# Float32 queries and keys turned by VectorE, and the scores of four heads in four row tiles of TensorE

## The chip, the core and the metric

The kernel runs on one core of one Trainium2 chip. Its time is the device time of one execution in microseconds (us), given as the median of several runs. A profiled execution has a span, from its first to its last instruction, and a time of its own a little longer than that.

## What is computed

One decoder layer on x of 8 sequences x 512 tokens x 256 numbers, all float32: self-attention with 16 heads of 16 numbers, cross-attention of one head with a bias matrix, and a mixture of 8 experts of which each token takes two. Cut to what matters:

```python
Q, K, V = x @ wq + bq, x @ wk + bk, x @ wv + bv
# reshape(B * H, S, D) of (8, 512, 256): a "head" is 32 consecutive tokens, 16 numbers x 512 rows
scores = einsum('bqd,bkd->bqk', Q, K) / sqrt(16)
ctx = einsum('bqk,bkd->bqd', softmax(scores), V)
x = layernorm(x + layernorm(ctx @ wo + bo + x) * gamma + beta)
x = layernorm(x + cross_attention(x, ctx_1024, fside))
x = layernorm(x + experts(x))
```

Since the reshape doesn't transpose, a head is the 512 rows of 16 numbers that 32 tokens make, so a tile of 128 tokens holds four whole heads. For each head the scores are 512 x 512.

## The kernel before

The work up to the experts goes by units of 128 tokens, 32 of them. Each engine's program is written out by hand, with its semaphores, as a software pipeline: `iteration` handles seven stages of seven different units at once (`LEADS`: front, the projections; peak, the maxima of the scores' rows; row, the maxima turned into a row; soft, the exponentials; attn, the output; cross, the cross-attention; route, the choice of experts). An iteration has 16 steps k, and every engine goes through the steps in order. The seven iterations at either end are written out, the 24 between are a loop of six turns of four. After that come 71 tiles of expert work (`run_tiles`), and a last layer norm.

In step k TensorE issues one score matmul for the maxima (tile `pm`, L759) and one for the exponentials (`pe`, L767), each into one of two banks, k % 2. Then come the sums of values (`pv`, L778, at k = 2 and 10), and then `side(k)`: the matmuls of the other stages. VectorE goes through `prompt(k)`, the reduction of the maxima (L1154, which frees bank k % 2 of `pm`), and `side(k)`. ScalarE goes through `side(k)`, then the exponential (L935, which frees the bank of `pe`). Before TensorE may write score k it must see the reduction or the exponential of k - 2.

The scores need float32. Before, each float32 query and key is split in three bf16 parts, and the parts are put side by side (`xq`, `xk`: ScalarE's copies at k = 3 and 6, VectorE's work at k = 5, 6, 9), so that a contraction of 96 rows (99 with the maxima's three parts) in one bf16 matmul gives the sum of the six products that count. TensorE turns those stacks with 32 bf16 transposes (L718, `STACKS`, k = 8, 11, 12, 13), ScalarE copies them out (`stack_evac`, L837) to `qs` and `ks`.

Semaphores: `s_red` counts reductions, `s_exp` exponentials, `s_q32` the projections with their bias.

Of the kernel before, what the change touches and what calls it, by code (L numbers as in the profile page):

```python
# [14 lines left out]
P = 128  # L15
# [12 lines left out]
TERMS = 6  # L28
KROWS = TERMS * D
VW = D + 1  # L30
OW = 32
NE = 8
# [61 lines left out]
def build_decoder(nc, a, out):  # L94

    ctx = ExitStack()
    with ctx:
# [45 lines left out]
        prob = carve(NJ * HEADS * S)  # L143
        vs = carve(4 * HEADS * NJ * VW).rearrange("p (u h w) -> p u h w", u=4, h=HEADS)
        carve(HEADS * NJ * S // 2 - 4 * HEADS * NJ * VW)
        qs = [carve(HEADS * S // 2).bitcast(BF16) for _ in range(4)]
# [3 lines left out]
        q32 = carve(3 * E, arena1)  # L150
        xq = carve(G * TERMS * D // 2, arena1).bitcast(BF16).rearrange("p (g a d) -> p g a d", g=G, a=TERMS)
        xk = carve(G * TERMS * D // 2, arena1).bitcast(BF16).rearrange("p (g a d) -> p g a d", g=G, a=TERMS)
# [3 lines left out]
        carve(4 * ET * FF - carved["b_arena1"], arena1)  # L156
        ks = [carve(HEADS * S // 2, arena1).bitcast(BF16) for _ in range(4)]
# [11 lines left out]
        xm = sb("xm", [P, 3, 16], BF16)  # L169
        xmr = sb("xmr", [P, 2, 16], F32)  # L170
        mrow = sb("mrow", [P, P], BF16)
# [77 lines left out]
        mrow_t = pv[:, 1, 0:P // 2].bitcast(BF16)  # L249
# [14 lines left out]
        s_h = sem("high_parts")  # L264
        s_r = sem("first_rest")
        s_m = sem("middle_parts")
        s_rep = sem("parts_replicated")
        s_tr = sem("stack_transposed")
        s_stk = sem("stack_written")
# [3 lines left out]
        s_xm = sem("max_parts")  # L273
# [89 lines left out]
        NCONST = 16  # L363

        STACKS = [8, 11, 12, 13]
        SUMS = {10: (0, 1), 2: (2, 3)}
# [42 lines left out]
        def _(sp):  # L409
# [16 lines left out]
            def iteration(st_, _):  # L426
# [12 lines left out]
                if u.real():  # L439
                    sp.wait_ge(s_mrow, at(u.n + 1))  # L440
                    for t in range(3):
                        sp.dma_start(qs[u.r][KROWS + t:KROWS + t + 1, :].rearrange("o (m q) -> o m q", q=P),
                                     mrow[16 * t:16 * t + 16, :]).then_inc(s_mr[u.r], 16)
                u = st_["front"]
                if u.real():
                    sp.wait_ge(s_q32, at(2 * u.n + 2))
                    sp.nop(nofuse=True)
                    if not (u.among_first(4)):
                        sp.wait_ge(s_pv, at(4 * u.n - 12))
# [13 lines left out]
            def with_weights(st_, entry):  # L463
# [3 lines left out]
                if not soft.fixed():  # L467
                    return
                if soft.off == UNITS - 3:
                    sp.wait_ge(s_vt, UNITS)  # L470
                    sp.wait_ge(s_tr, 4 * UNITS)
                    for g in range(4):
                        sp.wait_ge(s_vs[g], 256 * UNITS // 4)
                    load_w1(0, 1, 2, 3)
                if soft.off == UNITS - 2:
                    sp.wait_ge(s_mxq, 16 * UNITS)
                    sp.wait_ge(s_qkt, 16 * (UNITS - 2))
                    load_w1(4)
                    load_w2(6)
                if soft.off == UNITS - 1:  # L480
                    sp.wait_ge(s_pv, 4 * UNITS - 3)
                    load_w2(0)
                    sp.wait_ge(s_pv, 4 * UNITS - 2)
                    load_w2(1)
                    sp.wait_ge(s_qkt, 16 * UNITS)
                    load_w1(5)
                    load_w2(7)
                if soft.off == UNITS:
                    sp.wait_ge(s_pv, 4 * UNITS - 1)
                    load_w2(2)  # L490
# [41 lines left out]
        def _(pool):  # L532
            for t, v in ((identf, 0.0), (identb, 0.0), (before, 1.0), (onesb, 1.0), (half, -0.5)):
                pool.memset(t[:], v).then_inc(s_k, 1)
            pool.memset(xv[:, :, D:VW], 1.0).then_inc(s_k, 1)
            pool.memset(pad[:], 0.0).then_inc(s_k, 1)
# [77 lines left out]
        def _(pe):  # L614
# [10 lines left out]
            def side(k, st_):  # L625
# [28 lines left out]
                if k == 7 and row.real():  # L654
                    if attn.real():
                        pe.wait_ge(s_c, at(attn.n + 1))
                    pe.wait_ge(s_xm, at(4 * row.n + 4))
                    pe.nop(nofuse=True)
                    nc.tensor.transpose(mrow_t[0:48, :], xm[:].rearrange("p a b -> p (a b)"), identb[:]).then_inc(s_mt, 1)
# [50 lines left out]
                if k in STACKS and front.real():  # L710
                    n, z = STACKS.index(k), k % 2
                    if n % 2 == 0:
                        pe.wait_ge(s_rep, at(2 * front.n + 1 + n // 2))
                    bank(z, s_stk, 4 * front.n + n + 1)
                    for t in range(8):
                        g = 8 * (n % 2) + t
                        group = 4 * (g % 4) + g // 4
                        last = nc.tensor.transpose(zb(z)[0:KROWS, t * P:t * P + P], (xq if n < 2 else xk)[:, group].rearrange("p a d -> p (a d)"),  # L718
                                                   identb[:])
                    last.then_inc(s_tr, 1)  # L720
# [23 lines left out]

            def iteration(st_, entry):
# [5 lines left out]
                for k in range(16):  # L751
                    hh, j = divmod(k, NJ)
                    q0 = hh * S
                    if peak.real():
                        if k == 0:
                            pe.wait_ge(s_stk, at(4 * peak.n + 4))
                        if not (peak.first() and k < 2):
                            pe.wait_ge(s_red, at(16 * peak.n + k - 1))
                        nc.tensor.matmul(pm[:, k % 2, :], qs[peak.r][0:KROWS, q0 + j * P:q0 + j * P + P],  # L759
                                         ks[peak.r][0:KROWS, q0:q0 + S], start=True, stop=True).then_inc(s_mxq, 1)  # L760
                    if soft.real():
                        if k == 0:
                            pe.wait_ge(s_mr[soft.r], at(48 * soft.b + 48))
                        if not (soft.first() and k < 2):
                            pe.wait_ge(s_exp, at(16 * soft.n + k - 1))
                        j4, h4 = divmod(k, HEADS)
                        nc.tensor.matmul(pe_[:, k % 2, :], ks[soft.r][0:KROWS + 3, h4 * S + j4 * P:h4 * S + j4 * P + P],  # L767
                                         qs[soft.r][0:KROWS + 3, h4 * S:h4 * S + S], start=True, stop=True).then_inc(s_qkt, 1)
                    u = soft if k >= 6 else st_["attn"]
                    if k in SUMS and u.real():  # L770
                        pe.wait_ge(s_exp, at(16 * u.n + 4 * SUMS[k][1] + 4))
# [4 lines left out]
                        for jj in SUMS[k]:  # L776
                            for h in range(HEADS):
                                last = nc.tensor.matmul(osum[OW * h:OW * h + VW, :], vs[:, u.r, h, jj * VW:jj * VW + VW],  # L778
                                                        prob[:, (jj * HEADS + h) * S:(jj * HEADS + h + 1) * S],
                                                        start=jj == 0, stop=jj == NJ - 1)  # L780
                            last.then_inc(s_pv, 1)
# [46 lines left out]
        def _(act):  # L828
            act.wait_ge(s_k, NCONST)

            def stack_evac(n, front, z):

                dst = (qs if n < 2 else ks)[front.r]
                h = n % 2
                act.wait_ge(s_tr, at(4 * front.n + n + 1))
                o = dst[0:KROWS, :].rearrange("p (h g s) -> p g h s", h=HEADS, g=G)[:, 8 * h:8 * h + 8]
                act.activation(o, zb(z)[0:KROWS, :].rearrange("p (g h s) -> p g h s", g=8, h=HEADS), ACT.Copy).then_inc(s_stk, 1)  # L837

            def side(k, st_):
                front, peak, row, attn = st_["front"], st_["peak"], st_["row"], st_["attn"]  # L840
                cross, route = st_["cross"], st_["route"]
                if k == 4 and attn.real():
                    act.wait_ge(s_pv, at(4 * attn.n + 4))
# [3 lines left out]
                if k == 7 and row.real():  # L847
                    act.wait_ge(s_mt, at(row.n + 1))
                    if not row.first():
                        act.wait_ge(s_mr[row.plus(-1).r], at(48 * row.plus(-1).b + 48))  # L850
                    act.activation(mrow[0:48, :], mrow_t[0:48, :], ACT.Copy).then_inc(s_mrow, 1)
# [3 lines left out]
                if k == 3 and front.real():  # L855
                    act.wait_ge(s_q32, at(2 * front.n + 1))
                    if not front.first():
                        act.wait_ge(s_tr, at(4 * front.n))
                    act.activation(xq[:, :, 0, :], q32[:, 0:E].rearrange("p (g d) -> p g d", g=G), ACT.Copy)
                    act.activation(xk[:, :, 0, :], q32[:, E:2 * E].rearrange("p (g d) -> p g d", g=G), ACT.Copy).then_inc(s_h, 1)  # L860
# [5 lines left out]
                if k == 6 and front.real():  # L866
                    act.wait_ge(s_r, at(front.n + 1))
                    act.activation(xq[:, :, 3, :], q32[:, 0:E].rearrange("p (g d) -> p g d", g=G), ACT.Copy)
# [444 lines left out]
```

## Time and profile before

| | |
|---|---|
| median of 3 runs | 1506.27 us (1505.92 to 1508.42) |
| the profiled execution | 1507.75 us, of it the span 1506.0 us |
| TensorE busy in the span | 1374.2 us (91%), granted clock 0.963 on average |
| VectorE, ScalarE, GpSimd busy | 921.2, 767.7, 335.0 us |
| first projection (L632) of unit 0 | at 11.11 us |
| experts' matmuls (L807) | from 951.25 us on |

In the rows below, PE is TensorE's matmuls, PEld its weight loads, DVE is VectorE, ACT ScalarE, SPq the queue of DMAs that SyncE issues. A matmul of float32 stands as two MATMUL rows.

### The profile page before, as it was taken

To read this page: it belongs to the slowest core of one execution; us is meant where nothing else is said; L and a number is where in the kernel's file an instruction comes from. 1 tells how busy PE (TensorE), PEld (TensorE's weight loads), DVE (VectorE), ACT (ScalarE), POOL (GpSimd) and SP (SyncE) were. 2 spreads that over 40 slices of the span, in tenths; PEclk is the share of its full clock that TensorE was granted. 3 is DMA by queue.
4 is the path that set the end of the run, shared out by engine and by line. 5 is a ranking of instruction groups with operands and counts; after the bars stand their busy time and mean duration, and the time that the engine had idled before them with its cause. 6 is when DMAs were issued, how large, how long until landed. Compare 5 with 4: busy or idle time off the path is not lost.

```text
span 1506.0 us, 33301 instructions
## 1 busy us (share of the span) xinstructions
PE 1374.2 (91%) x8766; PEld 969.9 (64%) x8767; DVE 921.2 (61%) x2889; ACT 767.7 (51%) x1867; POOL 335.0 (22%) x333
## 2 busy tenths in 40 slices
PE   4899999998999999998999885799999999999990
PEld 2445555555554554555555443799999999999980
DVE  5777887887787887887888744333333333333325
ACT  2477676675675775766767661233333333333322
POOL 1001212112112121121121222333222322222222
PEclk8999999999999999999999997899999999999995
DMA  6111212112112111121121264222222222222216
GB/s 192 32 43 29 63 34 58 39 35 59 36 36 58 36 46 51 33 60 36 35 62 27 66 265 162 65 42 36 38 35 35 37 37 37 37 35 35 38 22 226
DMA packets 81970, 88.40 MB, mean 59 GB/s; under 512 B 35360, under 2 KB 70432, under 8 KB 79712
## 3 DMA queue, kind: packets, MB, share of 16 engines
q1 hardware_dynamic: 68112, 68.46, 15.4%
q0 software_dynamic: 13776, 19.09, 7.5%
q14 instruction: 61, 0.50, 0.1%
q8 instruction: 21, 0.34, 0.1%
HBM read 55.17 MB, written 27.47 MB: 55 GB/s over the span
## 4 chain that ended last, share of the span: by engine, by line
PE 75%; ACT 9%; DVE 6%; issue 6%; DMA 1%; SPq 1%; ACTq 0%; POOL 0%; DVEq 0%; POOLq 0%
PE p_pv L820 16%; PE p_pm L807 9%; PE p_pe L807 8%; PE p_pv L778 8%; PE p_pm L759 4%; PE p_pe L767 4%; PE p_pz L685 4%; PE p_pz L737 3%; PE p_pz L632 3%; ACT b_arena L935 3%; ACT b_arena L837 3%; PE p_pz L637 2%; PE p_pz L678 2%; PE p_pz L708 2%; DVE b_nmx L1154 2%
## 5 line engine op out<-in xcount | busy, mean ns | idle before, releaser
L1154 DVE TENSOR_REDUCE b_nmx<-p_pm 128x1 f32<-128x512 f32 x512 | 345.7, 686 | 58.2 <-PE p_pm L759 57.8
L935 ACT ACTIVATE b_arena<-p_pe 128x512 f32<-128x512 f32 x512 | 309.6, 608 | 85.4 <-PE p_pe L767 84.6
L820 PE MATMUL p_pv<-b_arena,b_kx 128*128 x1136 | 256.8, 379 | 0.0
L820 PEld LDWEIGHTS p_pv<-b_arena,b_kx 128*128 128x128 f32 x1136 | 210.8, 191 | 25.4
L603 POOL DMA_INDIRECT sums<-b_vx,b_kept x71 | 142.5, 2007 | 356.9 <-DVE b_vx L1226 321.3
L1226 DVE SCALAR_TENSOR_TENSOR b_vx<-p_pv,b_kept,b_bw 128x256 f32<-128x256 f32 x71 | 34.3, 484 | 305.8 <-PE p_pv L820 222.8
L759 PE MATMUL p_pm<-b_arena 96*128 96x512 bf16 x512 | 198.3, 387 | 14.1 <-DVE b_nmx L1154 10.1
L767 PE MATMUL p_pe<-b_arena 99*128 99x512 bf16 x512 | 196.4, 385 | 7.8 <-ACT b_arena L935 5.3
L554 POOL TENSOR_TENSOR b_rs<-b_ve,b_half 128x1 f32<-128x1 f32 x96 | 59.4, 619 | 582.5 <-DVE b_ve L988 581.8
L952 ACT ACTIVATE b_kx<-p_pm,b_b 128x128 f32<-128x128 f32 x288 | 82.0, 368 | 173.6 <-PE p_pm L807 173.6
L952 ACT ACTIVATE b_kx<-p_pe,b_b 128x128 f32<-128x128 f32 x280 | 79.8, 368 | 169.9 <-PE p_pe L807 169.9
L807 PE MATMUL p_pm<-b_x1t,b_arenaf 128*128 128x128 f32 x1152 | 135.8, 277 | 0.0
L837 ACT ACTIVATE b_arena<-p_pz 96x1024 bf16<-96x1024 bf16 x128 | 131.7, 1032 | 7.8 <-PE p_pz L718 7.8
L807 PEld LDWEIGHTS p_pm<-b_x1t,b_arenaf 128*128 128x128 f32 x1152 | 132.9, 194 | 0.1
L807 PE MATMUL p_pe<-b_x2t,b_arenaf 128*128 128x128 f32 x1120 | 130.8, 275 | 0.0
L778 PE MATMUL p_pv<-b_arena 128*17 128x512 f32 x1024 | 127.7, 618 | 0.7 <-ACT b_arena L935 0.7
L807 PEld LDWEIGHTS p_pe<-b_x2t,b_arenaf 128*128 128x128 f32 x1120 | 127.8, 192 | 0.0
L1208 DVE COPY b_arenaf<-b_arena 128x2048 f32 x71 | 87.4, 1231 | 40.8 <-issue 36.5
L767 PEld LDWEIGHTS p_pe<-b_arena 99*128 99x128 bf16 x512 | 50.8, 99 | 64.9 <-ACT b_arena L935 39.0
L718 PEld LDWEIGHTS p_pz<-b_identb,b_arena 128*96 128x96 bf16 x1024 | 72.0, 127 | 30.0 <-ACT b_arena L837 9.4
L718 PE MATMUL p_pz<-b_identb,b_arena 128*96 128x128 bf16 x1024 | 81.8, 225 | 5.2 <-DVE b_arena L1089 4.8
L577 POOL DMA_INDIRECT sorted_x<-b_pl,b_slot x64 | 65.2, 1018 | 90.3 <-DVE b_pl L1134 80.6
(166 smaller groups left out, 1858.4 us busy)
## 6 DMA issues: line engine op xcount, KB each, us to landing
b_arena<-in_w SPq DMA_DIRECT2D x16, 1024.0 KB, 9.3
b_xg<-sorted_x SPq DMA_DIRECT2D x71, 129.0 KB, 2.1
b_arena<-b_arena SPq DMA_DIRECT2D x512, 8.5 KB
b_phi<-in_phi SPq DMA_DIRECT2D x32, 256.0 KB, 3.3
b_arena<-in_xt SPq DMA_DIRECT2D x32, 128.0 KB, 2.4
b_arena<-in_ct SPq DMA_DIRECT2D x32, 128.0 KB, 2.6
b_xin<-in_x SPq DMA_DIRECT2D x32, 128.0 KB, 2.7
sums<-b_pl SPq DMA_DIRECT2D x32, 128.0 KB, 1.7
```

Of the source, the lines that this page charges most:

```text
L603: pool.indirect_dma_start(sums, bass.IndirectOffsetOnAxis(ap=kept[:, t.r, 1:2].bitcast(U32), axis=0), yo[:, t.r % 2, :], None, bounds_chec ...
L718: last = nc.tensor.transpose(zb(z)[0:KROWS, t * P:t * P + P], (xq if n < 2 else xk)[:, group].rearrange("p a d -> p (a d)"), identb[:])
L759: nc.tensor.matmul(pm[:, k % 2, :], qs[peak.r][0:KROWS, q0 + j * P:q0 + j * P + P], ks[peak.r][0:KROWS, q0:q0 + S], start=True, stop=True) ...
L767: nc.tensor.matmul(pe_[:, k % 2, :], ks[soft.r][0:KROWS + 3, h4 * S + j4 * P:h4 * S + j4 * P + P], qs[soft.r][0:KROWS + 3, h4 * S:h4 * S + ...
L778: last = nc.tensor.matmul(osum[OW * h:OW * h + VW, :], vs[:, u.r, h, jj * VW:jj * VW + VW], prob[:, (jj * HEADS + h) * S:(jj * HEADS + h + ...
L807: last = nc.tensor.matmul(hbank[:, c // 4, (c % 4) * P:(c % 4) * P + P], w1f[:, t.r % 2, e * FF + c * P:e * FF + c * P + P], xT[:, e, :], ...
L820: last = nc.tensor.matmul(pv[:, o.r % 2, 0:E], hidden[o.r % 2][:, c * P:c * P + P], arena2[:, bass.ds(expert * (FC * E) + c * E, E)], star ...
L837: act.activation(o, zb(z)[0:KROWS, :].rearrange("p (g h s) -> p g h s", g=8, h=HEADS), ACT.Copy).then_inc(s_stk, 1)
L935: act.activation(prob[:, c0:c0 + S], pe_[:, k % 2, :], ACT.Exp, scale=0.25).then_inc(s_exp, 1)
L952: last = act.activation(hidden[t.r % 2][:, c * P:c * P + P], (pm, pe_)[t.r % 2][:, c // 4, (c % 4) * P:(c % 4) * P + P], ACT.Gelu, bias=b1 ...
L1154: dve.tensor_reduce(nmx[:, peak.r % 2, k:k + 1], pm[:, k % 2, :], AX.X, ALU.max, negate=True).then_inc(s_red, 1)
L1208: dve.tensor_copy(w1f[:, n.r % 2, :], w1[:, bass.ds(expert * (ET * FF), ET * FF)]).then_inc(s_fw, 1)
```

## The change

The stacks go away. Queries and keys stay float32: VectorE adds the bias in two instructions and writes 16 numbers in every 32 columns of a tile `qk`, whose other columns hold zeros (for the keys also a one). At k = 3 it turns all of it in two transposes of 32 x 32 blocks (`dve.transpose`), after which head h of the unit lies on partitions 32h to 32h + 15. The negated maxima go as a 17th row beside the queries, now by four DMAs of float32 in place of three of bf16.

The score matmuls are now float32 with a contraction of 16 rows (17 for the exponentials), each in one of four row tiles of 32 rows. They are issued in groups of four: in even steps, scores k and k + 1 of both kinds, before the step's other work. In odd steps there are none. The exponentials' heads are moved by two, so that the four are in different row tiles and banks. Each still waits for the reduction or exponential of two steps earlier. ScalarE now does the exponential of step k ahead of `side(k)`. The sums of values stand at k = 2 (two blocks), 10 and 12 (one each). More expert weights fit into the freed space, so five of the 16 loads are made in the first four iterations, one at a time, in place of three at the start, and VectorE's four fills of `ks` at the start are gone.

```diff
-        qs = [carve(HEADS * S // 2).bitcast(BF16) for _ in range(4)]
+        qt, kt = zip(*[(carve(S), carve(S)) for _ in range(4)])
...
-        STACKS = [8, 11, 12, 13]
-        SUMS = {10: (0, 1), 2: (2, 3)}
+        SUMS = {10: (0,), 12: (1,), 2: (2, 3)}
...
+            def scores(k, peak, soft):
+
+                j, h = divmod(k, HEADS)
+                if peak.real():
+                    if k == 0:
+                        pe.wait_ge(s_qkt_t, at(peak.n + 1))
+                    if not (peak.first() and k < 2):
+                        pe.wait_ge(s_red, at(16 * peak.n + k - 1))
+                    r0 = RT * h
+                    nc.tensor.matmul(pm[:, k % 2, :], qt[peak.r][r0:r0 + D, j * P:j * P + P], kt[peak.r][r0:r0 + D, :],
+                                     start=True, stop=True).then_inc(s_mxq, 1)
+                if soft.real():
+                    if k == 0:
+                        pe.wait_ge(s_mr[soft.r], at(64 * soft.b + 64))
+                    if not (soft.first() and k < 2):
+                        pe.wait_ge(s_exp, at(16 * soft.n + k - 1))
+                    r0 = RT * ((h + 2) % HEADS)
+                    nc.tensor.matmul(pe_[:, k % 2, :], kt[soft.r][r0:r0 + D + 1, j * P:j * P + P], qt[soft.r][r0:r0 + D + 1, :],
+                                     start=True, stop=True).then_inc(s_qkt, 1)
...
                 for k in range(16):
...
+                    if k % 2 == 0:
+                        scores(k, peak, soft)
+                        scores(k + 1, peak, soft)
...
-                    dve.tensor_tensor(q32[:, 0:2 * E], pz[:, 0, :], bqkv[:, 0:2 * E], ALU.add).then_inc(s_q32, 1)
+                    for t in range(2):
+                        o = qk[:, G * t:G * t + G, 0:D].rearrange("p (j g) d -> p g j d", j=NJ)
+                        x, y = (v.rearrange("p (g j d) -> p g j d", j=NJ, d=D) for v in (pz[:, 0, t * E:t * E + E], bqkv[:, t * E:t * E + E]))
+                        last = dve.tensor_tensor(o, x, y, ALU.add)
+                    last.then_inc(s_q32, 1)
...
+                if k == 3 and front.real():
+                    dve.wait_ge(s_q32, at(2 * front.n + 1))
+                    if not front.among_first(4):
+                        dve.wait_ge(s_qkt, at(16 * front.n - 48))
+                    for t, dst in ((0, qt), (1, kt)):
+                        last = dve.transpose(dst[front.r], qk[:, G * t:G * t + G, :].rearrange("p a w -> p (a w)"))
+                    last.then_inc(s_qkt_t, 1)
```

On TensorE, in the steps k = 8 and 9 of one iteration, before the change (L703 are the router's logits, L708 the output projection, L718 a stack's transposes; in square brackets the semaphores waited for):

```order
L759 MATMUL p_pm<-b_arena 128x512 [waits s_max_reduced]
L765 REGISTER_ALU
L767 MATMUL p_pe<-b_arena 128x512 [waits s_exp_written]
L697 REGISTER_ALU [waits s_x2t_written]
L703 MATMUL p_pv<-b_rw,b_x2t 128x8 [waits s_max_row_written]
L703 MATMUL p_pv<-b_rw,b_x2t 128x8
L622 REGISTER_ALU [waits s_parts_replicated]
L718 MATMUL p_pz<-b_identb,b_arena 96x128 [waits s_cross_max]
L718 MATMUL p_pz<-b_identb,b_arena 96x128 x7
L758 REGISTER_ALU
L759 MATMUL p_pm<-b_arena 128x512 [waits s_max_reduced]
```

And the same place now (the router's logits are L687, the output projection L692):

```order
L727 MATMUL p_pm<-b_arena 128x512 [waits s_max_reduced]
L733 REGISTER_ALU
L735 MATMUL p_pe<-b_arena 128x512 [waits s_exp_written]
L725 REGISTER_ALU
L727 MATMUL p_pm<-b_arena 128x512 [waits s_max_reduced]
L733 REGISTER_ALU
L735 MATMUL p_pe<-b_arena 128x512 [waits s_exp_written]
L681 REGISTER_ALU [waits s_x2t_written]
L687 MATMUL p_pv<-b_rw,b_x2t 128x8 [waits s_max_row_written]
L687 MATMUL p_pv<-b_rw,b_x2t 128x8
L692 MATMUL p_pz<-b_arenaf,b_cxt 128x256 [waits s_context_t_written]
```

The scores of k = 9, which stood behind the logits, now stand ahead of them, and both side works follow one another up to the group of k = 10 and 11.

On VectorE, at the start of an iteration of the changed kernel, steps k = 0 to 3 (L1095 are the reductions of scores 0, 1, 2 and 3; the two adds are L983, the two transposes L1031):

```order
L1095 TENSOR_REDUCE b_nmx<-p_pm 128x1 [waits s_max_scores]
L983 TENSOR_TENSOR b_arena<-p_pz,b_arena 128x4x4x16 [waits s_proj_qk_done]
L983 TENSOR_TENSOR b_arena<-p_pz,b_arena 128x4x4x16
L1095 TENSOR_REDUCE b_nmx<-p_pm 128x1 [waits s_max_scores]
L990 TENSOR_TENSOR b_arena<-p_pz,b_arena 128x16x16 [waits s_values_moved2,s_proj_v_done]
L999 TENSOR_SCALAR b_pl<-b_y,b_mv,b_rs 128x256 [waits s_rows_scattered1,s_x2_stored1,s_rstd5]
L1095 TENSOR_REDUCE b_nmx<-p_pm 128x1 [waits s_max_scores] x2
L1031 STREAM_TRANSPOSE b_arena<-b_arena 128x512 [waits s_exp_scores,s_q32_written]
L1031 STREAM_TRANSPOSE b_arena<-b_arena 128x512
```

VectorE's own order of reductions and of work that waits for TensorE's side work is the same as before: the adds that wait for the projection stand ahead of the reduction of score 1.

## Rows read from the trace of the kernel before

**Rows 1.** The page: busy times, the chain by engine, one group (last: busy, mean ns).

```profile
PE 1374.2 (91%) x8766; PEld 969.9 (64%) x8767; DVE 921.2 (61%) x2889; ACT 767.7 (51%) x1867; POOL 335.0 (22%) x333
...
PE 75%; ACT 9%; DVE 6%; issue 6%; DMA 1%; SPq 1%; ACTq 0%; POOL 0%; DVEq 0%; POOLq 0%
...
L807 PEld LDWEIGHTS p_pm<-b_x1t,b_arenaf 128*128 128x128 f32 x1152 | 132.9, 194 | 0.1
```

**Rows 2.** Busy times in one iteration: us, PE, PEld, DVE, ACT, POOL, PEclk, DMA, GB/s.

```profile
400.90:427.00 26.10, 25.70 (x164) 14.82 (x163) 22.10 (x74) 18.46 (x40) 5.23 (x8) 1.00 0.17 46
```

**Rows 3.** Timeline of TensorE over that iteration: start us, duration us.

```profile
401.32 1.88 PE L632 MATMUL p_pz<-b_arena 128*128 128x512 f32 x4
...
403.48 1.06 PE L637 MATMUL p_pz<-b_arena 128*128 128x256 f32 x4
404.37 0.38 PE L759 MATMUL p_pm<-b_arena 96*128 96x512 bf16 x1
404.59 0.38 PE L767 MATMUL p_pe<-b_arena 99*128 99x512 bf16 x1
404.90 1.91 PE L778 MATMUL p_pv<-b_arena 128*17 128x512 f32 x16
406.74 0.44 PE L643 MATMUL p_pz<-b_identf,b_x 128*128 128x128 f32 x2
407.01 0.38 PE L759 MATMUL p_pm<-b_arena 96*128 96x512 bf16 x1
...
411.92 1.88 PE L685 MATMUL p_pz<-b_kx,b_qxt 128*128 x4
...
413.86 0.38 PE L767 MATMUL p_pe<-b_arena 99*128 99x512 bf16 x1
...
414.80 0.38 PE L759 MATMUL p_pm<-b_arena 96*128 96x512 bf16 x1
...
415.24 0.51 PE L703 MATMUL p_pv<-b_rw,b_x2t 128*128 128x8 f32 x4
...
421.60 0.61 PE L718 MATMUL p_pz<-b_identb,b_arena 128*96 128x128 bf16 x8
...
423.87 1.99 PE L737 MATMUL p_pz<-b_vx,b_arenaf 128*128 x8
...
427.44 1.88 PE L632 MATMUL p_pz<-b_arena 128*128 128x512 f32 x4
```

**Rows 4.** Timeline of VectorE in the same iteration.

```profile
400.61 0.48 DVE L1065 SCALAR_TENSOR_TENSOR b_y<-p_pz,b_sum,b_x 128x256 f32<-128x256 f32 x1
401.01 0.68 DVE L1154 TENSOR_REDUCE b_nmx<-p_pm 128x1 f32<-128x512 f32 x1
...
405.38 0.41 DVE L1030 TENSOR_TENSOR b_arena<-p_pz,b_arena 128x256 f32<-128x256 f32 x1
...
413.98 0.69 DVE L1054 CUSTOM_DVE_ANT_0 b_arenaf<-p_pz,b_arenaf 128x512 f32<-128x512 f32 x1 [0.71 <-PE p_pz L685]
...
414.81 1.29 DVE L1154 TENSOR_REDUCE b_nmx<-p_pm 128x1 f32<-128x512 f32 x2
416.02 0.15 DVE L1097 COPY b_lg<-p_pv 128x8 f32<-128x8 f32 x1
...
417.58 0.69 DVE L1154 TENSOR_REDUCE b_nmx<-p_pm 128x1 f32<-128x512 f32 x1
...
423.06 0.14 DVE L1121 TENSOR_SCALAR b_gate<-b_gate 128x1 f32<-128x1 f32 x1
...
424.03 0.68 DVE L1154 TENSOR_REDUCE b_nmx<-p_pm 128x1 f32<-128x512 f32 x1
```

**Rows 5.** Timeline of ScalarE in the same iteration.

```profile
407.21 0.39 ACT L865 ACTIVATE b_x1t<-p_pz 128x256 f32<-128x256 f32 x1 [2.94 <-PE p_pz L643]
407.50 0.59 ACT L935 ACTIVATE b_arena<-p_pe 128x512 f32<-128x512 f32 x1
```

**Rows 6.** Busy times in a stretch of the experts' part, columns as in rows 2.

```profile
1000.00:1400.00 400.00, 400.00 (x2765) 374.82 (x2765) 134.36 (x334) 125.44 (x440) 112.28 (x55) 1.00 0.23 36
```

More of the change, by code:

```diff
@@ L656, in side @@
                         pe.wait_ge(s_c, at(attn.n + 1))
[L657 removed]
+                    pe.wait_ge(s_red, at(16 * row.n + 16))
                     pe.nop(nofuse=True)
[L659 removed]
+                    nc.tensor.transpose(mrow_t[0:16, :], nmx[:, row.r % 2, :], identf[:]).then_inc(s_mt, 1)
                 if k == 3 and route.real():
@@ L709, in side @@
                     last.then_inc(s_o, 1)
[L710 to L720, printed above, removed]
                 if k == 10 and cross.real():
@@ L751, in iteration @@
                 for k in range(16):
[L752 to L768, printed above, removed]
+                    if k % 2 == 0:
+                        scores(k, peak, soft)
+                        scores(k + 1, peak, soft)
                     u = soft if k >= 6 else st_["attn"]
                     if k in SUMS and u.real():
-                        pe.wait_ge(s_exp, at(16 * u.n + 4 * SUMS[k][1] + 4))
+                        pe.wait_ge(s_exp, at(16 * u.n + 4 * SUMS[k][-1] + 4))
                         if SUMS[k][0] == 0:
@@ L777, in iteration @@
                             for h in range(HEADS):
[L778 to L781, printed above, removed]
+                                nc.tensor.matmul(osum[OW * h:OW * h + VW, :], vs[:, u.r, h, jj * VW:jj * VW + VW],
+                                                 prob[:, (jj * HEADS + h) * S:(jj * HEADS + h + 1) * S],
+                                                 start=jj == 0, stop=jj == NJ - 1).then_inc(s_pv, 1)
                     side(k, st_)
@@ L849, in side @@
                     if not row.first():
-                        act.wait_ge(s_mr[row.plus(-1).r], at(48 * row.plus(-1).b + 48))
-                    act.activation(mrow[0:48, :], mrow_t[0:48, :], ACT.Copy).then_inc(s_mrow, 1)
+                        act.wait_ge(s_mr[row.plus(-1).r], at(64 * row.plus(-1).b + 64))
+                    act.activation(mrow[0:16, :], mrow_t[0:16, :], ACT.Copy).then_inc(s_mrow, 1)
                 if k == 3 and route.real():
@@ L969, in _ @@
         def _(dve):
-            for g in range(4):
-                dve.memset(ks[g][KROWS:KROWS + 3, :], 1.0).then_inc(s_k, 1)
             dve.memset(osum, 0.0).then_inc(s_k, 1)
@@ L1039, in prompt @@
                     dve.tensor_scalar(pl[:, g, 0, 0:E], y2[:], mv[:, 2, 0:1], rs[:, 2:3], ALU.subtract, ALU.mult).then_inc(s_x2, 1)
-                if k == 5 and front.real():
-                    dve.wait_ge(s_h, at(front.n + 1))
-                    for t, h in ((0, xq[:, :, 0, :]), (1, xk[:, :, 0, :])):
-                        q = groups(q32[:, t * E:t * E + E])
-                        last = dve.tensor_tensor(q, q, h, ALU.subtract)
-                    last.then_inc(s_r, 1)
                 if k == 6 and attn.real():
```

128 lines of the change are left out of this document (38 added, 90 removed).

## The prediction

> **What bounds the kernel now.** I read the page first. TensorE is busy 91% of the span and has 75% of the chain that ended last [rows 1]. Then one iteration of the steady part: TensorE busy 25.70 of 26.10 us at the full granted clock, VectorE 22.10, ScalarE 18.46 [rows 2]. The iteration repeats every 26.12 us (L632 at 401.32 and again at 427.44 [rows 3]). So a gain has to shorten TensorE's queue, and work taken from ScalarE or VectorE counts only through what TensorE waits for.
>
> In TensorE's timeline the reader is to see how dense the queue is. A score matmul lasts 0.38 us, but the next one starts 0.22 behind it; so a row's duration less about 0.17 is the time its stream takes in the queue. By that measure a projection L632 takes 1.71, L637 0.89, a set of eight transposes L718 0.44. L637's shape recurs as L708 and L742, taken at 0.87. The 50-odd rows of the iteration, of which [rows 3] has the first, the last and twelve between, add up to 24.9 us in this way. About 1.2 us of waits are in the 26.1 already.
>
> One step shows what four tiles at once do. L778 is 16 float32 rows, eight matmuls, each alone worth 0.86 (half of L632's 1.71). They take 1.84 us, 404.90 to 406.74, in column tiles of 17 columns: four run at once at no loss. But the change of tile shape shows: the stream before ended at 404.59 + 0.22 = 404.81, and L778 began at 404.90. The same 0.10 stands behind it.
>
> **What the change removes, adds and moves, per iteration.**
>
> Scores: 32 bf16 matmuls of 0.22 are 6.9 us. Now eight groups of four float32 matmuls, 0.86 each if the four row tiles run at once as the column tiles do: 6.9 us. Nothing gained or lost. No row shows row tiles; the bounds are 0.86 (as L778) and 3.44 (one after another). I take the first, the nearer row.
>
> Transposes removed: 4 x 0.44 = -1.8 us of TensorE. ScalarE loses its stack copies and splits, VectorE the splits; both have idle time, so nothing of that is counted.
>
> Tile shape: before, two stretches of L778 and one small transpose stand between full-size work, five changes. Now each group of scores is entered and left (16), and the sums of values, which follow a group in three places, add one each: 15 more, at 0.10: +1.5 us. The Trainium skill, TensorEngine Tiling (Array Packing), Key Properties, says that changing the tiling mode drains TensorE; the trace agrees, with the 0.10 on either side of L778. Were the whole 0.17 us of a matmul's tail paid at each change, the fifteen would cost 2.6.
>
> First loads: behind a stop, a float32 matmul's 128-column load is not hidden. L737, behind a wait, lasts 1.99 against the 1.88 of an equally long L632 or L685. So +0.10 for each of eight groups and five sides: +1.3 us (bounds 0, all loads pulled ahead, and 2.5, if the four loads of a group also go one behind another at the 0.115 us each that 132.9 us for 1152 loads gives [rows 1]).
>
> Waits are the large term. The second score of a group, k + 1, waits for reduction k - 1. VectorE reaches that reduction only behind work which itself waits for TensorE's side work of the last group. Before, another side work stood between; now TensorE has only the sides of the pair to do. For each pair I set VectorE's way, from the start of the side work to the end of the reduction (0.69, plus 0.06 to the matmul), against TensorE's (streams of both sides, 0.10 for the change):
> - k = 11 waits for reduction 9, behind the routing steps, behind L703. L703 to L1097: 415.24 to 416.02 = 0.78; routing 416.02 to 417.58 = 1.56; 0.75: 3.1 us. TensorE: 0.34 + 0.87 + 0.10 = 1.3. Wait 1.8.
> - k = 15 waits for reduction 13: reduction 12 (0.6), slot steps 423.06 to 424.03 = 0.97, 0.75, 0.2 for the group's tail: 2.5. TensorE has the one block of sums and two changes: 1.1. Wait 1.4.
> - k = 9, reduction 7, behind L1054, behind L685: 411.92 to 413.98 = 2.06, then 0.83, 0.75: 3.6. TensorE: 1.71 + 0.72 (413.86 + 0.22 to 414.80) + 0.10 = 2.5. Wait 1.1.
> - k = 5: ScalarE's exponential of k = 3, behind the copy L865 that waits for L643: 406.74 to 407.21, 407.50, + 0.59 and 0.06: 1.4. TensorE: 0.27 + 0.22 + 0.10 = 0.6. Wait 0.8.
> - k = 3, reduction 1, behind the two adds, behind L632: 1.88 + 0.7 (two of 0.41, overlapping by 0.1) + 0.75 = 3.3. TensorE: 1.71 + 0.89 + 0.10 = 2.7. Wait 0.6.
> - k = 1, reduction 15, behind L1065, behind L737: 1.99 + 0.40 + 0.75 = 3.1. TensorE: 1.82 + 0.87 + 0.10 = 2.8. Wait 0.4.
> - k = 7 and 13: none, since sides and averages come first.
>
> Together 6.1 us [rows 3 to 5], in place of the 1.2 that are there. Behind each waiting score all of TensorE's queue stands, side work included, so nothing covers it. The TensorEngine Tiling page, PSUM Bottleneck, says that tiling speeds up TensorE but not the evacuation of PSUM; here the rows of VectorE say the same.
>
> The two transposes are not in the trace. As 512-element instructions they cost 0.68 (as L1154) at the least; I bound them by 2.0 each. VectorE has some 3 us after reduction 3 until score 4 is there (the wait of k = 5 gives it), so both ends are hidden; over 3 us together they would delay the reduction of k = 4, but score 6 needs that only 3 us later. The fourth row DMA adds 0.6 us to SyncE's queue, which is idle half of the iteration.
>
> Sum: -1.8 + 1.5 + 1.3 + 6.1 - 1.2 = +5.9 us, 26.1 to 32.0. Units 3 to 28 run this way: 26 x 5.9 = +153. Ends: the start gains about 4 (VectorE's four fills, before the first matmul at 11.1) and about 7 by unit 0's shorter way to its scores, and loses some 16 in four iterations that wait in part: +5. Iteration 29: +5. 30 and 31 have no reductions: changes of shape and the wait of k = 5, +3 each. The experts' part, TensorE busy 400 of 400 us [rows 6], stays. 1507.75 + 153 + 5 + 5 + 6 = 1677 us, and 1.5 less for the median: 1675.
>
> **Rivals.**
> - Row tiles that don't run at once. Groups take 3.44; the waits absorb a third of that: +13 us an iteration more, about 2000 us. L778 speaks against it, for it that its weights have 17 columns and these 128. Chance 0.04, with 0.03 for partial forms above 1770.
> - Waits partly hidden, VectorE's way being shorter than I add it, since its rows overlap and its other work has shrunk: 3 us fewer, 1595; between 1509 and 1600. Chance 0.12.
> - Faster: TensorE does not stop for the second score. If the wait of one row tile held only that tile, or if the reductions were early, the queue would be 24.9 - 1.8 + 1.5 = 24.6 us, loads hidden: -1.5 x 28, about 1465. It decides where the waits of an iteration sum to less than 1.2 + 1.8 - 1.5, about 1.5 us. For it speaks that ScalarE and VectorE have lost work; against it that the chains above contain none of the work that was removed. Chance 0.07.
> - The Trainium skill, TensorE: Matmul & The Clock Gate, Measured speedup vs the span model, gives 3.07x for four row tiles of 512 columns. By that a group would take 1.12 us, +0.1 to 0.2 over mine: 1700. It stays inside the forecast.
>
> **How the numbers follow.** The forecast's mechanism (1600 to 1770) has 0.72; its own size follows from the bounds: loads hidden gives 1640, loads one behind another 1710. No change has 0.02. A difference of 0.2% is about what a measurement of this kernel tells from none. To hold 8 in 10 the range takes in the upper two thirds of the second rival: 1545 to 1770. Slower 0.91, same 0.02, faster 0.07.
>
> **What would show it.** An iteration of about 32 us. Four score matmuls that start within 0.3 us where none waits. TensorE's largest waits for reductions at k = 11, 15 and 9, of 1 to 2 us, and one for an exponential at k = 5. L718 and L837 gone, VectorE's busy share lower, the gap of 0.10 on both sides of each group. A granted clock clearly under 0.96 would add to the time by a way that I don't count. I am wrong if these waits are absent, or if a group alone takes well over 1.2 us.

## The result, and the profile after

The changed kernel takes 1805.7 us (median of 4 runs, 1798.5 to 1812.0) against 1506.9: 1.198 times the time of before, 95% interval 1.193 to 1.203. The forecast was 1675 us with a range of 1545 to 1770; the kernel is slower, as predicted, but by 299 us where 168 were forecast, outside the range. The profiled execution took 1812.0 us.

The page of the changed kernel: span, busy times, TensorE and its granted clock in 40 slices, the chain by engine, the costliest groups.

```profile
span 1810.0 us, 32310 instructions
...
PE 1699.0 (94%) x8766; PEld 1013.5 (56%) x8767; DVE 879.6 (49%) x2597; ACT 639.7 (35%) x1611; POOL 335.7 (19%) x336
...
PEclk7669777798998879888987997686999999999995
...
PE 86%; DVE 7%; issue 4%; DMA 1%; ACT 1%; SPq 1%; DVEq 0%; POOL 0%; POOLq 0%; ACTq 0%
...
L735 PE MATMUL p_pe<-b_arena 17*128 17x512 f32 x1024 | 500.3, 756 | 1.5 <-ACT b_arena L892 1.5
L727 PE MATMUL p_pm<-b_arena 16*128 16x512 f32 x1024 | 483.2, 771 | 19.3 <-DVE b_nmx L1095 16.1
```

TensorE is busy 94% of a longer span, where it was 91% [rows 1]; VectorE and ScalarE fell from 61% and 51% to 49% and 35%. The row to look at is PEclk: in the 28 slices ahead of the experts it goes between 6 and 9, where before all but the first and the last two of that part print 9. The mean granted clock is 0.865; before it was 0.963. A float32 score matmul that lasts 0.59 or 0.69 us at full clock has a mean of 0.76.

Two groups of scores, in TensorE's timeline (start us, duration us). The first five rows are from the group of steps 6 and 7. The last three are from the group of 10 and 11: the two rows of the maxima's score of k = 10, and the first row of that of k = 11.

```profile
404.46 0.69 PE L727 MATMUL p_pm<-b_arena 16*128 16x512 f32 x1
404.46 0.69 PE L735 MATMUL p_pe<-b_arena 17*128 17x512 f32 x1
404.47 0.69 PE L727 MATMUL p_pm<-b_arena 16*128 16x512 f32 x1
404.48 0.69 PE L735 MATMUL p_pe<-b_arena 17*128 17x512 f32 x1
404.99 0.59 PE L727 MATMUL p_pm<-b_arena 16*128 16x512 f32 x1
...
405.53 0.70 PE L669 MATMUL p_pz<-b_kx,b_qxt 128*128 x1
...
412.11 1.22 PE L727 MATMUL p_pm<-b_arena 16*128 16x512 f32 x1
...
413.13 1.06 PE L727 MATMUL p_pm<-b_arena 16*128 16x512 f32 x1
...
413.37 1.22 PE L727 MATMUL p_pm<-b_arena 16*128 16x512 f32 x1
```

Four row tiles start within 0.02 us and TensorE's next work stands 1.07 us behind them: 0.96 for the group, with its exposed first load (0.69 against 0.59), and 0.10 for the change of tile shape, as forecast. Eight microseconds on, the same instructions last 1.22 and 1.06: the array has fallen from 2.4 to 1.2 GHz.

Windows of the changed kernel: an iteration early in the loop, one later, and the experts (columns as in rows 2).

```profile
244.00:281.50 37.50, 37.35 (x164) 17.59 (x163) 21.04 (x65) 14.45 (x33) 5.24 (x8) 0.77 0.11 33
425.80:459.97 34.17, 33.73 (x164) 15.35 (x163) 21.13 (x65) 14.56 (x32) 5.34 (x7) 0.90 0.13 36
...
1300.00:1700.00 400.00, 400.00 (x2758) 374.47 (x2757) 133.49 (x330) 126.94 (x444) 112.22 (x55) 1.00 0.23 36
```

Against 26.10 us at 1.00 [rows 2] an iteration takes 37.5 at 0.77 or 34.2 at 0.90. A clock of 0.90 over 34.17 us is 6.8 us at half clock, 0.77 over 37.50 is 17.2. So 10.4 us more at half clock cost 3.3 us: 0.32 us for each. Carried on to no half clock at all the iteration would take 34.17 - 0.32 x 6.8 = 32.0 us, the forecast's number. The experts' part is as it was [rows 6]. What the forecast left out is the clock. The mean of 0.865 is (1 - 0.865) x 2 x 1810 = 489 us at half clock; before, 0.963 is (1 - 0.963) x 2 x 1506 = 111. The 378 us more are worth 0.32 x 378 = 121 us of the 131 that are missing. This is an estimate by two iterations; the rate of a pair of whole kernels is given with the first experiment. Why the clock fell, and whether the rest of the sum holds when it doesn't, the experiments had to show.

### The profile page after: what moved, and what is told of

Same layout as the page of the kernel before. It is cut to its first block, busy times and chain, and to the rows that moved or that the text cites. A ratio compares the mean times of both kernels' runs of the same rounds, so it can differ in the third digit from the quotient of the medians.

```text
span 1810.0 us, 32310 instructions
## 1 busy us (share of the span) xinstructions
PE 1699.0 (94%) x8766; PEld 1013.5 (56%) x8767; DVE 879.6 (49%) x2597; ACT 639.7 (35%) x1611; POOL 335.7 (19%) x336
## 4 chain that ended last, share of the span: by engine, by line
PE 86%; DVE 7%; issue 4%; DMA 1%; ACT 1%; SPq 1%; DVEq 0%; POOL 0%; POOLq 0%; ACTq 0%
PE p_pm L727 21%; PE p_pv L798 13%; PE p_pv L757 8%; PE p_pm L785 7%; PE p_pe L785 7%; PE p_pz L710 4%; PE p_pe L735 4%; PE p_pz L669 4%; PE p_pz L616 3%; DVE b_nmx L1095 3%; PE p_pz L654 2%; PE p_pz L692 2%; PE p_pz L698 2%; PE p_pz L662 2%; PE p_pz L621 2%
## 5 line engine op out<-in xcount | busy, mean ns | idle before, releaser
L735 PE MATMUL p_pe<-b_arena 17*128 17x512 f32 x1024 | 500.3, 756 | 1.5 <-ACT b_arena L892 1.5
L727 PE MATMUL p_pm<-b_arena 16*128 16x512 f32 x1024 | 483.2, 771 | 19.3 <-DVE b_nmx L1095 16.1
L892 ACT ACTIVATE b_arena<-p_pe 128x512 f32<-128x512 f32 x512 | 298.5, 598 | 506.7 <-PE p_pe L735 500.9
L1095 DVE TENSOR_REDUCE b_nmx<-p_pm 128x1 f32<-128x512 f32 x512 | 344.2, 688 | 234.5 <-PE p_pm L727 234.4
L727 PEld LDWEIGHTS p_pm<-b_arena 16*128 16x128 f32 x1024 | 143.8, 218 | 201.6 <-DVE b_nmx L1095 132.3
L1167 DVE SCALAR_TENSOR_TENSOR b_vx<-p_pv,b_kept,b_bw 128x256 f32<-128x256 f32 x71 | 34.4, 484 | 306.3 <-PE p_pv L798 228.0
L757 PE MATMUL p_pv<-b_arena 128*17 128x512 f32 x1024 | 173.3, 781 | 0.0
L735 PEld LDWEIGHTS p_pe<-b_arena 17*128 17x128 f32 x1024 | 146.7, 214 | 24.4 <-ACT b_arena L892 21.5
L757 PEld LDWEIGHTS p_pv<-b_arena 128*17 128x17 f32 x1024 | 21.9, 104 | 131.2 <-issue 111.9
L710 PE MATMUL p_pz<-b_vx,b_arenaf 128*128 (+1 forms) x256 | 81.1, 472 | 1.5 <-ACT b_arenaf L881 1.5
```

Of the source, the lines that this page charges most:

```text
L710: last = nc.tensor.matmul(pz[:, 0, 0:E], p5t[:, j, :], vx[:, bass.ds(par * (QB * E) + j * E, E)], start=j == 0, stop=j == QB - 1)
L727: nc.tensor.matmul(pm[:, k % 2, :], qt[peak.r][r0:r0 + D, j * P:j * P + P], kt[peak.r][r0:r0 + D, :], start=True, stop=True).then_inc(s_mx ...
L735: nc.tensor.matmul(pe_[:, k % 2, :], kt[soft.r][r0:r0 + D + 1, j * P:j * P + P], qt[soft.r][r0:r0 + D + 1, :], start=True, stop=True).then ...
L892: act.activation(prob[:, c0:c0 + S], pe_[:, k % 2, :], ACT.Exp, scale=0.25).then_inc(s_exp, 1)
L1095: dve.tensor_reduce(nmx[:, peak.r % 2, c0:c0 + 1], pm[:, k % 2, :], AX.X, ALU.max, negate=True).then_inc(s_red, 1)
```

## The experiments

Ten kernels, all edits of the changed one. Each was timed beside the kernel before, which took 1507 to 1509 us at a clock of 0.961 to 0.966 every time, on whichever chip. Two theories of the clock: R, too few rows of the array are at work in the score groups (16 and 17 of each 32); W, the waits of some 6 us an iteration for banks let it fall.

**1. All 32 rows (`rows32`).**

```
-  qt[peak.r][r0:r0 + D, ...], kt[peak.r][r0:r0 + D, :]
+  qt[peak.r][r0:r0 + RT, ...], kt[peak.r][r0:r0 + RT, :]
-  kt[soft.r][r0:r0 + D + 1, ...], qt[soft.r][r0:r0 + D + 1, :]
+  kt[soft.r][r0:r0 + RT, ...], qt[soft.r][r0:r0 + RT, :]
```

> The score matmuls contract all 32 rows of their row tile, where the changed kernel contracts 16 and 17 of them; the rows that are added hold zeros, and every instruction, queue and wait is the same. The changed kernel took 1806 us at a mean granted clock of 0.865, with stretches at half clock that return every 34 us in the loop. Theory R (rows): few rows of the array at work in the score groups let the clock fall; then the mean clock rises to about 0.93 to 0.97, an iteration of the loop goes from 34.2 to about 32 us, and the time is 1670 to 1720 us. Rival W (waits): it is the some 6 us in which TensorE stands still for the banks in each iteration, and the exits of tile shapes, after which the clock falls; then nothing changes, and the time stays within 1% of 1806 us, clock 0.86 to 0.87.

1700.4 us, ratio 1.128 (1.126 to 1.130), clock 0.945: 105 us less, through work that computes nothing. A window of one iteration, and rows of it in TensorE's timeline:

```profile
516.26:548.16 31.90, 31.12 (x164) 14.50 (x164) 20.96 (x65) 14.61 (x33) 5.35 (x8) 1.00 0.14 35
```

```profile
531.06 0.69 PE L727 MATMUL p_pm<-b_arena 32*128 32x512 f32 x1
...
532.34 0.69 PE L727 MATMUL p_pm<-b_arena 32*128 32x512 f32 x1 [0.15 <-DVE b_nmx L1095]
...
534.98 0.69 PE L727 MATMUL p_pm<-b_arena 32*128 32x512 f32 x1
...
536.44 0.69 PE L727 MATMUL p_pm<-b_arena 32*128 32x512 f32 x1 [0.33 <-DVE b_nmx L1095]
...
541.23 0.69 PE L727 MATMUL p_pm<-b_arena 32*128 32x512 f32 x1
...
542.65 0.69 PE L727 MATMUL p_pm<-b_arena 32*128 32x512 f32 x1 [0.29 <-DVE b_nmx L1095]
...
546.58 0.69 PE L727 MATMUL p_pm<-b_arena 32*128 32x512 f32 x1
...
547.02 0.69 PE L727 MATMUL p_pm<-b_arena 32*128 32x512 f32 x2
```

The clock of this iteration is 1.00, and it lasts 31.9 us. The wait of a second half is the distance of its start from the first half's: 1.28 (k = 9), 1.46 (k = 11), 1.42 (k = 15), 0.44 (k = 1); the same distances at k = 3 and 5 are 0.66 and 0.81. The bracket shows only the last bit, where the array has run dry; that is why a list of waits by engine shows so little of them. The mean clock leaves 187 us at half clock, 76 more than before, worth 0.32 x 76 = 24 us: 1675 + 24 is what was measured. The two profiled executions, 1812.0 and 1700.2 us with 489 and 187 us at half clock, give a rate of 0.37, by which the 378 us above are worth 140.

W alone does not explain the changed kernel, since the waits are all still there. But it is not refuted either. Of the 25 iterations from 153 us on, 15 stand at 1.00 and ten at 0.90 to 0.95, among them iterations without a turn of the loop, such as

```profile
381.20:415.30 34.10, 33.66 (x165) 15.44 (x163) 21.05 (x65) 14.50 (x33) 5.34 (x8) 0.90 0.15 41
```

In the changed kernel none of 25 is above 0.95. Full rows remove most of the fall and not all of it.

**2. One half of it (`pm32`).** Only the first pair of lines above, for L727.

> The changed kernel (1806 us, clock 0.865) with 32 rows contracted in the matmuls of the maxima alone (L727); those of the exponentials (L735) keep 17. The kernel with 32 rows in both took 1700 us at 0.945. If what counts is how much of the array works on the average, half of the step back is seen: clock 0.88 to 0.93, 1720 to 1790 us. If one of the two alone is enough, it is as the kernel with both, 1700 to 1715 us; if the other alone spoils it, it stays at 1795 us or more. In the start, where only L727 runs, it should go as the kernel with both: the units up to 170 us begin at its times.

1737.6 us, ratio 1.152 (1.149 to 1.154), clock 0.910: 68 of the 105 us, and somewhat over half of the rise in the clock. Up to 153 us, where only L727 is at work at first, it goes as `rows32` goes. In the loop three iterations in four still have a stretch at half clock and the fourth, with the turn of the loop in it, has none:

```profile
459.40:493.80 34.40, 31.98 (x166) 14.46 (x164) 21.25 (x66) 14.73 (x33) 5.42 (x8) 1.00 0.12 32
493.80:527.80 34.00, 33.55 (x164) 15.51 (x163) 21.09 (x65) 14.47 (x33) 5.26 (x8) 0.90 0.13 39
```

**3. Banks read in pairs (`early`, `early32`).** VectorE and ScalarE read both banks of a pair before the side work; `early32` has 32 rows as well.

```
-  for k in range(16): prompt(k); reduce(k); side(k)
+  for k in range(0, 16, 2):
+      prompt(k); reduce(k); reduce(k + 1)
+      side(k); prompt(k + 1); side(k + 1)
-  for k in range(16): exponential(k); side(k)
+  for k in range(0, 16, 2):
+      exponential(k); exponential(k + 1); side(k); side(k + 1)
```

> VectorE reads both banks of a pair (the maxima of k and k+1) before it does the side work of k, and ScalarE reads both banks of its pair (two exponentials) before its side work, so that a pair's banks come back earlier; contraction rows, groups and tile shapes stay. In the changed kernel the bank waits are some 6 us of each iteration (0.45, 0.65, 0.81, 1.28, 1.26 and 1.43 us before the groups of steps 1, 3, 5, 9, 11 and 15). Theory R (few contraction rows let the clock fall): the waits go, the clock stays at about 0.86, and an iteration goes from 34.2 to about 28 us: 1640 us, 1610 to 1680. Rival W (the waits let the clock fall): the clock rises to 0.95 or more with them gone, and an iteration comes to about 26 to 27 us: 1530 us, 1500 to 1570.

> Both edits of the two kernels beside it: all 32 rows contracted (the added ones hold zeros), and each pair of banks read before the side work. With both suspects gone either theory gives a mean clock of 0.95 or more and an iteration of 26 to 27 us (1.07 us for each of eight score groups in place of eight pairs of two row tiles, no transposes, waits under 1 us): 1520 us, 1480 to 1560. A clock that stays under 0.90 here would speak against both, for the row tiles or the changes of tile shape as such; then 1620 us or more.

`early`: 1753.9 us; its executions go from 1720 us at a clock of 0.893 to 1765 at 0.855, too far apart for an interval, and the profiled one took 1758 at 0.863, as low as in the changed kernel, though the fastest is not. `early32`: 1652.1 us, ratio 1.098 (1.094 to 1.102), clock 0.943. `early32` missed by 132 us, `early` by 80 to 125 against the higher of its two forecasts: an iteration at full clock takes 29.4 us, not 26 to 28. The reason is in the list of what TensorE waited for in `early32` (us in total, times, longest):

```profile
PE p_pz L692 <- ACT b_cxt L866: 42.2, 32, 1.9
PE p_pz L698 <- ACT b_arenaf L873: 24.4, 28, 2.5
PE p_pv L636 <- ACT b_ot L816: 21.5, 31, 1.2
```

Some 3 us an iteration came back as new waits: ScalarE's copies and the softmax of the cross attention now stand behind two exponentials. For the clock, `early` is the interesting one. Two iterations of the profiled execution, same instructions:

```profile
269.60:299.00 29.40, 26.44 (x167) 12.84 (x163) 20.56 (x62) 14.16 (x32) 4.68 (x6) 1.00 0.09 21
680.40:714.80 34.40, 32.31 (x168) 14.51 (x164) 21.22 (x65) 14.16 (x32) 5.28 (x8) 0.80 0.12 35
```

With the waits halved the clock can be full or fall in the same queue: up to 600 us iterations of 1.00 and of 0.76 stand side by side, and from 646 us on none is above 0.81. `early32`, with full rows, has 1.00 in 11 of the 25 iterations from 152 us on and 0.86 to 0.95 in the others. So gaps in TensorE's work let the clock fall with 32 rows too, if less far.

**4. VectorE's order alone (`dve32`).** As `early32`, with ScalarE's loop as it was.

> The kernel with 32 rows (1700 us, 31.9 us an iteration at full clock) with VectorE's order alone changed: the maxima of k and k+1 both before the side work of k; ScalarE keeps its order. The kernel with both orders changed takes 1652 us, 29.4 us an iteration. If VectorE alone holds the banks, and ScalarE's new order only makes its side work late (L816, L866, L873: 3.0 us an iteration), this is faster than both: 26.5 to 28 us an iteration, 1570 to 1620 us. If ScalarE's banks come back as late as VectorE's, only the shorter of the two waits goes, and it lies between: 1650 to 1700 us.

1606.4 us, ratio 1.065 (1.064 to 1.067), 28.4 us an iteration, where 26.5 to 28 was expected: the time is inside its range, the iteration just outside. VectorE held most of the banks. Of the six waits in `rows32` its four at k = 1, 3, 9 and 11 are gone, and that of k = 15 is down to 0.45 us; ScalarE's, at k = 5, still takes 0.8. Two of ScalarE's copies are late here as well, though less than in `early32`:

```profile
491.52 1.13 PE L692 MATMUL p_pz<-b_arenaf,b_cxt 128*128 128x256 f32 x4 [0.82 <-ACT b_cxt L866]
...
495.21 0.65 PE L698 MATMUL p_pz<-b_identf,b_arenaf 128*128 128x128 f32 x4 [0.50 <-ACT b_arenaf L873]
```

Reading ScalarE's banks in pairs cost 46 us (1652.1 against 1606.4).

**5. The late copies put ahead (`best32`, `best16`).** ScalarE's L816, L866 and L873 before the exponentials of steps 4, 8 and 10, TensorE's L715 in step 13; `best16` is the same with 16 and 17 rows.

```
+  early(k)     # k = 4: L816, k = 8: L866, k = 10: L873
   exponential(k); exponential(k + 1); side(k); side(k + 1)
-  if k == 15 and peak.real():     # TensorE, L715
+  if k == 13 and peak.real():
```

> The kernel with 32 rows and paired reads (1652 us; 29.4 us for an undisturbed iteration), with what was late there mended. In an iteration of it at full clock TensorE stands 0.67 us before the transposes of L636, 1.30 before L692 and 0.99 before L698, for ScalarE's L816, L866 and L873, which stand behind two exponentials; and some 0.45 us before the group of step 14. Here ScalarE does L816, L866 and L873 ahead of the two exponentials of steps 4, 8 and 10, and TensorE does L715 in step 13 in place of 15, between the groups of 12 and 14. If these waits go and none takes their place (theory), an undisturbed iteration is 26.0 to 26.7 us and the time 1652 - 30 x 3.0 = 1562 us, 1535 to 1585. Rival: the exponentials, begun later, or the group of step 0, which has lost L715 from before it, are late in turn, and half or more is given back: 1600 us or more. To beat the kernel before (1507 us; 26.1 us an iteration) the iteration would have to come under 25.5 us, which the streams of about 26 us forbid.

> The kernel of 1540 us (32 rows contracted, all waits inside an undisturbed iteration gone, 26.4 us at full clock, mean clock 0.948) with 16 and 17 rows contracted again, as the changed kernel has them. The test of the waits as the cause of the clock is complete here: TensorE has no gap in an iteration. Theory R (rows at work in the score groups): the clock falls all the same, to 0.84 to 0.90, half-clock stretches add 3 to 5 us to an iteration, and the time is 1620 to 1690 us. Rival W (standing still lets the clock fall): with no gaps the clock stays at 0.94 or more and the time within 1% of 1540 us.

`best32`: 1539.8 us, ratio 1.020 (1.019 to 1.022), clock 0.948. `best16`: 1571.1 us, ratio 1.041 (1.038 to 1.043), clock 0.928. An iteration and the start of `best32`, then of `best16`:

```profile
450.60:477.00 26.40, 26.40 (x165) 12.75 (x164) 20.84 (x64) 14.24 (x32) 5.33 (x8) 1.00 0.18 49
...
8.00:170.00 162.00, 147.64 (x641) 63.83 (x641) 91.70 (x188) 49.79 (x106) 9.59 (x14) 0.82 0.19 57
```

```profile
450.60:477.00 26.40, 26.40 (x167) 12.87 (x163) 20.73 (x65) 14.13 (x32) 5.30 (x7) 1.00 0.16 46
...
8.00:170.00 162.00, 147.87 (x509) 60.67 (x510) 76.94 (x150) 37.67 (x78) 7.36 (x11) 0.67 0.16 45
```

`best32` did what was expected. `best16` came out between the theories, and both lose: with no waits 16 rows leave the plain iterations of the loop at 1.00, so with four row tiles in a group few rows alone are not enough. What is left of the difference lies mostly in the start, 0.67 against 0.82: there 20 of the 27 us between the two profiled executions arise. With four row tiles in a group, few rows and waits together bring the loop's clock down furthest, and either alone costs far less.

**6. The grouping undone (`steps`, `steps32`).** The scores of each step issued in it, two row tiles at a time.

```
-  if k % 2 == 0:
-      scores(k, peak, soft)
-      scores(k + 1, peak, soft)
+  scores(k, peak, soft)
```

> The grouping alone undone: the four score matmuls of a step k are issued in step k, so there are 16 groups of two row tiles at a time in an iteration in place of 8 groups of four; float32 operands, 16 and 17 rows, the banks and who reads them stay. Each bank is then asked for one step at a time, and the waits of about 6 us an iteration should nearly go, while the stream of scores doubles (16 times 0.96 in place of 8 times 0.96, +7.7 us) with 16 more exits of a tile shape (+0.8 to 1.6 us). If the waits are worth what I put them at, the sum is an iteration of 35 to 37 us at the clock of the changed kernel: 1870 us, 1800 to 1950. If the clock hangs on the waits alone it rises to 0.95 and the time is about 1760 us; if it hangs on the rows at work it stays under 0.88. Rival: should two of the row tiles of a step run one behind the other when the other pair isn't there, it is over 2000 us.

> The grouping undone as in the kernel whose score matmuls are issued step by step (2092 us, 35.3 us an iteration when its half-clock stretches are taken out, mean clock 0.813), now with all 32 rows of a row tile contracted, of which the added ones hold zeros. If the rows at work decide about the clock, the clock rises here as it did with groups of four (0.865 to 0.945), to 0.90 to 0.95, with iterations of 35.3 us at full clock: 1506 + 31 x 9.2 + 20 = 1810 us, 1780 to 1880. If with two row tiles at a time even full tiles are too few, the clock stays under 0.85 and the time above 1980 us.

`steps`: 2091.9 us (2041 to 2144), outside its range. The four executions took 2041, 2063, 2120 and 2144 us at 0.813, 0.805, 0.781 and 0.770; the first was profiled. `steps32`: 1802.7 us, ratio 1.195 (1.193 to 1.196), clock 0.949. Two iterations of `steps`, one of `steps32`:

```profile
701.20:738.80 37.60, 37.60 (x166) 15.58 (x164) 21.10 (x64) 14.63 (x32) 5.35 (x8) 0.91 0.12 32
738.80:788.10 49.30, 48.86 (x165) 20.06 (x163) 22.07 (x66) 14.61 (x32) 6.24 (x10) 0.67 0.09 25
```

```profile
553.40:588.40 35.00, 34.49 (x166) 14.58 (x164) 21.36 (x66) 14.62 (x32) 5.39 (x8) 1.00 0.13 37
```

In `steps` TensorE is busy 37.60 of 37.60 us and the clock still falls, with two tiles of 16 or 17 rows at work in a group in place of four. So waits are not needed where the rows are fewer still. Nor is it the changes of tile shape: `steps32` enters and leaves sixteen groups an iteration in place of eight, at 1.00. The expectation's rival for more than 2000 us, that the two row tiles of a step run one behind the other, is not what happened; they start together:

```profile
703.16 0.69 PE L727 MATMUL p_pm<-b_arena 16*128 16x512 f32 x1
703.17 0.69 PE L735 MATMUL p_pe<-b_arena 17*128 17x512 f32 x1
```

At full clock the grouping, with all its waits, is worth 35.0 - 31.9 = 3.1 us an iteration, 102 us of the whole (1802.7 against 1700.4). With 16 and 17 rows it is worth 235 to 258 us (the two faster executions of `steps` against 1805.7), so some 145 us of clock on top.

**7. The start filled (`fill32`).** `best32`, with the two idle row tiles filled while only the maxima run.

```
+  elif peak.real():    # soft not there yet; nobody reads pe_
+      nc.tensor.matmul(pe_[:, k % 2, :], kt[peak.r][r0:r0 + RT, ...],
+                       qt[peak.r][r0:r0 + RT, :], start=True, stop=True)
```

> The kernel of 1540 us (32 rows, no waits in an iteration) with the start filled: in the two iterations in which only the maxima are computed, each group of score matmuls gets its other two row tiles filled with matmuls into the unused exponential banks, whose results nobody reads. In that kernel these iterations, with two row tiles at a time, take 31.3 and 29.8 us with 52 us of 62 at half clock, where the kernel before took 14.8 and 16.5 us at 0.9 and more. If the rows at work decide here as well, the clock is above 0.85 from 20 to 80 us, the two iterations take 18 to 21 us each, and the time is 1540 - 20 = 1520 us, 1512 to 1530. If the start's clock hangs on something else (its gaps of up to 2.6 us before the groups, for VectorE), nothing changes: 1535 to 1545 us.

1526.9 us, ratio 1.012 (1.010 to 1.013), clock 0.967. Two windows of the start, of `best32` and of `fill32`:

```profile
17.00:49.00 32.00, 27.35 (x52) 11.71 (x52) 12.31 (x24) 1.91 (x3) 0.73 (x2) 0.55 0.12 32
49.00:79.00 30.00, 27.53 (x58) 11.28 (x57) 13.28 (x23) 1.12 (x4) 0.00 (x0) 0.56 0.06 16
```

```profile
17.00:49.00 32.00, 25.45 (x87) 10.91 (x86) 14.14 (x26) 1.91 (x3) 0.54 (x1) 0.68 0.12 33
49.00:66.00 17.00, 14.69 (x78) 6.38 (x77) 10.98 (x19) 0.89 (x3) 0.00 (x0) 1.00 0.03 5
```

Work whose result nobody reads saved 13 us; 20 were expected. The second of the two iterations, from 48.0 us on, went from 29.8 to 19.4 us; the first, up to 48, stayed at 31, so of the two iterations that were expected at 18 to 21 us one is there. This is the fastest form found, and the kernel before is still 1.2% faster. The loop is not where it loses: from the fourth iteration to the last projection the two take 750.1 and 749.8 us, since the iterations with the loop's turn are shorter now (29.8 against 31.4) and the plain ones longer (26.4 against 26.1). It loses 8 us before the fourth iteration (67.4 against 59.0) and 10 between the last projection and the experts (151.9 against 142.2).

## Why the prediction missed, step by step

**The groups**, right: 0.96 + 0.10 us, tiles 0.02 us apart, no serial tiles. The Trainium skill, TensorE: Matmul & The Clock Gate, Measured speedup vs the span model, gives 3.07x for four row tiles; by that figure a group is estimated at 4 x 0.86 / 3.07 = 1.12 us. The rows here give 0.96, and the measurement decides.

**Streams**, right: `best32` has 26.4 us an iteration with 0.35 of waits left, so 26.0 against 24.9 - 1.8 + 1.5 + 1.3 = 25.9. The removed transposes, changes of shape and first loads are tested as a sum, not singly. The bound of 2.5 for the loads does not follow from its own figures, which give 1.3 + 8 x 3 x 0.115 = 4.1; the four tiles of a group start together, so that bound was never near.

**Waits**, right in sum: 31.9 - 26.0 = 5.9 against 6.1. Singly k = 11 has 1.46 for 1.8, k = 9 has 1.28 for 1.1; the other four are as forecast within 0.06. In part the sum is right because these two errors cancel.

**VectorE's transposes**, right: hidden, at 0.69 us each:

```profile
L1031 DVE STREAM_TRANSPOSE b_arena<-b_arena 128x512 f32<-128x512 f32 x64 | 41.4, 686 | 0.0
```

**The start and the end**, wrong. The start was put at +5; the fourth iteration begins at 77.9 us, where it began at 59.0 before. Part of that is the clock again, as `fill32` shows (67.4). From the last projection to the experts' first matmul it is 185 us against 142; of these 43 us more, 23 stay in `rows32`, and the forecast has 17 for these iterations (5.9 + 5 + 3 + 3).

**The sum**, wrong, and this is the step that failed. It adds durations from rows at full clock and takes 32.0 us for each of 26 iterations, as if the new instructions would be granted the same clock. The forecast says of a granted clock clearly under 0.96 that it would add to the time "by a way that I don't count", and gave it neither a price nor a rival. It measured 0.865. By the two rates above this is worth 121 to 140 us, and 131 were missing. With full tiles the same sum is off by 25 us, and the 76 us more at half clock are worth 24 to 28. That it comes out so closely is in part luck: the start and the end were put too low, and the iterations with the turn of the loop too high (34.4 us at 1.00 in `rows32` against 31.4 before, 3 more and not 5.9).

That the cause is the clock, and that it hangs on the rows at work, is shown by three pairs whose instructions and queues are the same but for the rows contracted: the changed kernel and `rows32`, `steps` and `steps32`, `best16` and `best32`. That waits have a part in it is shown by the first pair beside the last: 105 us with them, 31 without. The Trainium skill, TensorE: Matmul & The Clock Gate, A second HAM failure mode: psum-queue depth-cycling, says that short idle times between groups of matmuls that cycle through PSUM banks make the clock swing. The changed kernel agrees, with 0.73 to 0.95 in its loop, and so do the ten iterations of `rows32` under 1.00; the other 15, with the same waits, do not, and `steps` falls without any. Which quantity the chip looks at stays open.

## What to carry to other kernels

Price the clock as a term of its own whenever a change cuts the rows that TensorE's matmuls contract or puts waits into its queue; here, with four row tiles in a group, few rows cost 31 us without waits (`best16` against `best32`) and 105 with them (the changed kernel against `rows32`). With two row tiles they cost some 240 to 260 us without any. If a row tile has rows to spare, zero them and contract them all: the matmuls last 0.69 and 0.59 us either way. Before matmuls are grouped over several banks, look which engine gives each bank back, and move what stands ahead of that read, not everything behind it.

## What was not expected of the hardware

- TensorE's clock fell while TensorE was busy without a gap: 37.60 of 37.60 us at 0.91, in groups of two row tiles with 16 and 17 rows each. With 32 rows the same instructions held 1.00 in nearly all of the loop.
- Rows of zeros count too: the clock went from 0.865 to 0.945 though all that was added to the contraction is zero.
- The same queue can run at different clocks in one execution: in `pm32` an iteration of 34.4 us at 1.00 (with the turn of the loop in it) is followed by one of 34.0 at 0.90.
